# Cross-attention and mixture of experts: value-fold pieces and unread products in TensorE's setup, one VectorE operation at the end of even bodies, and spare tiles that name their own tokens

## The chip, the cores and the metric

One Trainium2 chip, one core of it. The metric is the device time of one execution in microseconds (us). Each of the medians below is of several executions; the profile is of one.

## The reference

The input `x` is 4 batches of 1024 tokens of 256 numbers, the context 4 times 77 rows of 192. Two layers, each added to its input:

```
def attention(x, context):            # on layernorm(x)
    q = x @ Wq; k = context @ Wk; v = context @ Wv      # 8 heads of 64
    attn = softmax(einsum('bhsd,bhld->bhsl', q, k) * 64 ** -0.5)
    return einsum('bhsl,bhld->bhsd', attn, v) @ Wo + bo
def ffn(x):                           # on layernorm(x)
    logits = x @ gate                 # 8 experts
    w, idx = top_k(logits, 2); w = softmax(w)
    return sum over the 2 chosen experts e of w_e * ((silu(x @ w0[e]) * (x @ w1[e])) @ wo[e])
x = x + attention(layernorm(x), ctx); x = x + ffn(layernorm(x))
```

## The kernel before

**Setup.** The weights of attention are folded: `A` (16 jobs, per head and half of the 256) is the product of query and key weights, and `B` (per batch 5 pieces of 128 key rows; 20 jobs) that of value and output weights, gate included. TensorE's jobs stand in one list: `ctxT`, `kT`, `wqT`, `vT`, `woT`, `mean`, then `woG` (the job at index `GATE_AT`) and `bo`, then `A` (up to `B_AT`), then the first piece of `B` of each batch (`HEADS`, 4 jobs), then the rest of each batch (`batch(b)`, 4 jobs each). A job writes a PSUM bank; ScalarE copies it out (`take`) and VectorE takes the low half of it (`lower`), and only then may the next job of that bank begin (`gone(n)` waits for it). `HEADS` and `batch` share three banks, so the fourth of `HEADS` waits for the first to be lowered. On TensorE `make(range(B_AT))` is followed by `gone(B_AT - 1)`, a wait for the last job of `A` to be copied and lowered, and then by the bodies; `making` says after which body which pieces of `B` are made. On VectorE the four `HEADS` are lowered (L791) after body -2, whose first operation is `xT_lo` of tile 0.

**Attention.** 32 tiles of 128 tokens go through a software pipeline: `attend` calls `body(i)` of each engine for i = -4 to 37, written out for i under 12 and from 28 on, and as a hardware loop of four bodies in between. `live(c)` is work on tile i + c. Two tiles make a pair: what `pair(4)` to `pair(7)` enclose (layernorm, top 2 of the gate, rank among the rows of an expert, scatter of the rows) runs once in two bodies, `pair(4)` and `pair(6)` in even bodies, `pair(5)` and `pair(7)` in odd ones. Each engine runs its instructions in the order of the text and waits on semaphores. The names in the order of one even body: ScalarE makes `xT_hi` (L656), VectorE `xT_lo` (L851), then `ve` (L858), from which GpSimd makes `r2` by a power (L521), and VectorE `rows` (L878), the indices (L886), with `r2` the chain `nt`, `rstd2`, `lead` (L899 to L914), then `rtot` (L923), `x` (L928), the maxima `top` (L953) and from them `bias` (L957), for which ScalarE's eight exponentials of the next tile wait (L666). GpSimd multiplies `prob` by `rtot` (L543).

**Expert weights.** During the bodies ScalarE rounds the experts' weights to f16, a quarter of an expert each body (`w_hi`, L685), and VectorE takes the remainder one body later (`w_lo`, L890); when it is done SP may load the next expert's part into `stage`.

**Experts.** Rows of an expert are padded to tiles of 128. The program has room for 71 tiles (`NF`); with these inputs the experts get 1132, 1087, 979, 781, 915, 921, 1548 and 829 rows, which makes 69 tiles, and the last two of the 71 are spare: their rows are zeros. Every tile ends in an indirect DMA of GpSimd that adds 128 rows into `out` (L570), at the tokens which each row's note names. Rows of padding and all rows of spare tiles name the 128 rows behind the output. `tab_new` holds 16 for a tile that must wait for the additions of the three tiles before it to have landed, because it may name the same tokens, and 0 otherwise; it is 16 where the expert changes and for every spare tile.

Of the kernel before, what the change touches and what calls it, by code (L numbers as in the profile page):

```python
# [5 lines left out]
P = 128  # L6


def xattn_moe(nc, x_in, ctx_in, wq_in, wk_in, wv_in, wo_in, bo_in, gate_in, w0_in, w1_in, w2_in, out):
    f32, f16 = mybir.dt.float32, mybir.dt.float16  # L10
    i32, u32 = mybir.dt.int32, mybir.dt.uint32
# [7 lines left out]
    E, _, F = w0_in.shape  # L19
# [41 lines left out]
    with stack:  # L61
# [152 lines left out]
        other, differs = (prob[0:1, 1, 3 * NL + E * E + n * NL:3 * NL + E * E + (n + 1) * NL] for n in range(2))  # L214
# [164 lines left out]
        def _(sp):  # L379
# [56 lines left out]
            def attend_body(i, q, live, pair, part):  # L436
                body(i, q, live, pair, part)
                if isinstance(i, int) and i == TAIL - 1:
                    first_loads()
# [3 lines left out]
            def all_rows():  # L443
                sp.wait_ge(s["table_ready"], 1)
                sp.wait_ge(s["pad_filled"], 16 * E)
                sp.wait_ge(s["spare_filled"], 16 * (NF - SURE + 1))
                for n in range(2):
                    sp.wait_ge(scattered[n], 16 * 2 * TOPK * NW // 2)
                sp.sem_inc(s["rows_complete"], 1)
# [27 lines left out]
        def _(pool):  # L477
# [98 lines left out]
            def attend_body(i, q, live, pair, part):  # L576
                body(i, q, live, pair, part)

                if isinstance(i, int) and i == TAIL + 3:
                    pool.wait_ge(s["early_table"], 1)  # L580
                    pool.wait_ge(s["x1_stored"], 16 * NT)
                    pool.wait_ge(s["spare_filled"], 16 * (NF - SURE + 1))
# [178 lines left out]
        def _(dve):  # L761
# [83 lines left out]

            def body(i, q, live, pair, part):
# [40 lines left out]
                if part(-1):  # L887
                    ex, quarter = part(-1)
                    dve.wait_ge(s["w_hi_ready"], ex * 4 + (quarter + 1))
                    v.scalar_tensor_tensor(one(w_lo, ex * 4 + quarter), stage[:, quarter * WPART:(quarter + 1) * WPART], SW,  # L890
                                           one(w_hi, ex * 4 + quarter), ALU.mult, ALU.subtract).then_inc(s["w_lo_ready"], 1)
# [71 lines left out]
                if pair(5):  # L963
# [6 lines left out]
                    with nc.allow_low_precision(reason="one of the summands is not 0, a whole number below 2^24"):  # L970
                        v.tensor_reduce(row_at[:, wp, :, :], row_ch[:, wp, :, :, :], AX.X, ALU.add).then_inc(s["rows_ready"], 1)

# [76 lines left out]
            def late_steps(n):  # L1049
# [25 lines left out]
                elif n == 4:  # L1075
                    v.tensor_scalar(other[:, :], eid[:, :], float(E), 16.0, ALU.is_equal, ALU.mult)
# [10 lines left out]
                else:  # L1087
# [3 lines left out]
                    v.scalar_tensor_tensor(tab_new[:, NE:NF], differs[:, :], 16.0, other[:, :], ALU.mult, ALU.max).then_inc(s["new_table"], 1)  # L1091
# [15 lines left out]
        def _(pe):  # L1107
# [25 lines left out]
            def make(ns):  # L1133
                for n in ns:
                    what, m, k = jobs[n]
                    if what not in begun:
# [54 lines left out]
            making = {-3: [*HEADS, *batch(0)], -1: batch(1), 0: [*batch(2), *batch(3)]}  # L1191
# [140 lines left out]
```

## Time and profile before

| what | us |
|---|---|
| three runs, median | 528.32 |
| three runs, lowest and highest | 526.95, 528.89 |
| the profiled execution, its own time | 530.2 |
| its span in the profile | 528.4 |
| busy: TensorE, ScalarE, VectorE, GpSimd | 480.6, 303.5, 295.1, 267.9 |

The span has four stages: setup up to about 42 us, attention up to about 216, a change-over up to about 240, and the experts, in which TensorE is busy for 99% of the time, to 517; behind that only the last additions run. The profile names engines PE (TensorE), PEld (its weight loads), ACT (ScalarE), DVE (VectorE), POOL (GpSimd) and SP (SyncE), and L12 is line 12 of the kernel. In brackets behind a row stands the idle time of the engine just before it and what ended it; a wait for several semaphores is put down to one of them. PE's clock is given as a share of 2.4 GHz; 0.50 is the level of 1.2 GHz.

### The profile page before, as it was taken

What the parts mean: (1) busy time and instruction counts of PE and PEld (TensorE: products, weight loads), DVE (VectorE), ACT (ScalarE), POOL (GpSimd) and SP (SyncE); (2) the same over time, 40 slices, a digit from 0 to 9 for tenths busy, and PEclk for the clock granted to TensorE, in tenths of its full rate; (3) what the DMA queues carried; (4) which work ended last, traced back from release to release, by engine and by line L of the source; (5) the groups of instructions that cost most, each with busy time, mean ns of one, the idle gap of its engine ahead of it and who ended that gap; (6) DMA issues with size and microseconds to landing.
All of it is one profiled execution on the core that took longest, in us unless ns stands there. A gap on an engine that the chain in (4) does not pass through costs nothing.

```text
span 528.4 us, 12718 instructions
## 1 busy us (share of the span) xinstructions
PE 480.6 (91%) x2931; PEld 316.1 (60%) x2932; DVE 295.1 (56%) x989; ACT 303.5 (57%) x949; POOL 267.9 (51%) x280
## 2 busy tenths in 40 slices
PE   8789999899989998789989999999999999999970
PEld 4557777777767776545555555665655565565650
DVE  1876689989999899874533333333333333333320
ACT  3557999899989997554334344444344444343430
POOL 9000138888888888767343433443433433433432
PEclk9869999999999999989999999999999999999997
DMA  8930134454353543368997978888888978888871
GB/s 245 326 109 1 56 105 143 153 164 158 119 171 133 172 147 109 107 162 142 205 149 119 132 115 136 144 133 131 129 130 132 147 121 136 130 125 134 143 106 21
DMA packets 159038, 71.86 MB, mean 136 GB/s; under 512 B 127980, under 2 KB 152225, under 8 KB 159009
## 3 DMA queue, kind: packets, MB, share of 16 engines
q1 hardware_dynamic: 134785, 52.66, 43.7%
q0 software_dynamic: 13424, 18.23, 20.3%
q10 hardware_dynamic: 10800, 0.63, 1.5%
q8 instruction: 12, 0.20, 0.2%
q14 instruction: 17, 0.14, 0.1%
HBM read 18.93 MB, written 24.63 MB: 82 GB/s over the span
## 4 chain that ended last, share of the span: by engine, by line
PE 44%; DVE 17%; ACT 12%; issue 10%; DMA 9%; SPq 6%; DVEq 0%; POOLq 0%; ACTq 0%; POOL 0%
PE ps L1116 13%; PE ps L1118 13%; PE ps L1117 13%; ACT prob L666 7%; DMA a_hi<-stage 5%; DMA out<-x,note 4%; DVE top L953 2%; SPq L463 2%; DVE w_lo L890 2%; SPq L423 2%; SPq L329 2%; DVE x L928 1%; PE ps L1159 1%; PE ps L1158 1%; DVE stage L976 1%
## 5 line engine op out<-in xcount | busy, mean ns | idle before, releaser
L1116 PE MATMUL ps<-w_hi,a_hi 128*128 x568 | 186.0, 327 | 11.9 <-DMA a_hi<-stage 8.9
L570 POOL DMA_INDIRECT out<-x,note x71 | 110.7, 1560 | 168.4 <-DMA out<-x,note 83.5
L1117 PE MATMUL ps<-w_lo,a_hi 128*128 x568 | 185.8, 327 | 0.0
L1118 PE MATMUL ps<-w_hi,a_hi 128*128 x568 | 185.6, 327 | 0.0
L976 DVE SCALAR_TENSOR_TENSOR stage<-ps,stage 128x512 f32<-128x512 f32 x71 | 49.1, 691 | 125.9 <-PE ps L1118 115.0
L710 ACT ACTIVATE stage<-stage 128x512 f16<-128x512 f32 x71 | 44.7, 629 | 97.5 <-DVE stage L976 92.7
L1200 PE MATMUL ps<-b_all,pT 128*128 128x264 f32 (+1 forms) x320 | 78.9, 394 | 15.4 <-DVE logit L930 14.0
L666 ACT ACTIVATE prob<-ps,bias 128x77 f32<-128x77 f32 x256 | 79.7, 359 | 15.7 <-DVE bias L957 15.6
L1116 PEld LDWEIGHTS ps<-w_hi,a_hi 128*128 128x128 f16 x568 | 55.7, 98 | 54.4 <-issue 19.6
L980 DVE TENSOR_TENSOR stage<-stage 128x512 f16<-128x512 f32 x71 | 49.2, 693 | 51.6 <-ACT stage L710 51.6
L1118 PEld LDWEIGHTS ps<-w_hi,a_hi 128*128 128x128 f16 x568 | 55.8, 98 | 36.9 <-issue 0.6
L1117 PEld LDWEIGHTS ps<-w_lo,a_hi 128*128 128x128 f16 x568 | 55.7, 98 | 35.2 <-issue 0.3
L705 ACT ACTIVATE stage<-ps 128x512 f32<-128x512 f32 x71 | 42.4, 597 | 58.5 <-PE ps L1118 51.7
L1200 PEld LDWEIGHTS ps<-b_all,pT 128*128 128x128 f32 x320 | 58.3, 190 | 29.5 <-issue 15.0
L513 POOL DMA_INDIRECT expert_rows<-rows,row_at x64 | 66.3, 1036 | 17.5 <-issue 15.0
L543 POOL TENSOR_TENSOR prob<-prob,rtot 128x616 f32<-128x616 f32 x32 | 39.1, 1221 | 58.4 <-DVE rtot L923 56.9
L666 ACT ACTIVATION_READ_ACCUMULATOR prob<-ps,bias 128x1 f32 x256 | 61.6, 240 | 0.0
L747 ACT ACTIVATE x<-ps,note 128x256 f32<-128x256 f32 x71 | 33.6, 474 | 12.8 <-PE ps L1118 12.1
L1116 PE MATMUL ps<-a_hi,xT_hi 128*128 (+2 forms) x128 | 37.8, 296 | 0.0
L1118 PE MATMUL ps<-a_hi,xT_lo 128*128 (+2 forms) x128 | 37.8, 295 | 0.0
L1117 PE MATMUL ps<-a_lo,xT_hi 128*128 (+2 forms) x128 | 37.8, 295 | 0.0
L890 DVE SCALAR_TENSOR_TENSOR w_lo<-stage,w_hi 128x768 f16<-128x768 f32 (+1 forms) x32 | 30.3, 947 | 0.6 <-PE ps L1118 0.6
(204 smaller groups left out, 615.7 us busy)
## 6 DMA issues: line engine op xcount, KB each, us to landing
stage<-in_L_ffn_w_kernel SPq DMA_DIRECT2D x16, 512.0 KB, 3.6
x<-in_x SPq DMA_DIRECT2D x4, 1024.0 KB, 11.0
stage<-in_L_ffn_wo_kernel SPq DMA_DIRECT2D x8, 512.0 KB, 3.3
out<-x SPq DMA_DIRECT2D x32, 128.0 KB
expert_rows<-pad SPq DMA_DIRECT2D x11, 136.0 KB, 5.9
a_hi<-expert_rows SPq DMA_TRANSPOSE x71
a_hi<-stage SPq DMA_TRANSPOSE x71, 3.3
note<-expert_rows ACTq DMA_DIRECT2D x71, 1.0 KB, 2.3
```

What stands on the lines that cost most here:

```text
L513: nc.gpsimd.indirect_dma_start(xg[:, :], bass.IndirectOffsetOnAxis(ap=row_at[:, wp, tile, k:k + 1], axis=0), rows[:, wp, tile, :], None).t ...
L570: nc.gpsimd.indirect_dma_start(out[:, :], bass.IndirectOffsetOnAxis(ap=note_u[:, sl, 1:2], axis=0), yo[:, sl, :], None, compute_op=ALU.add ...
L666: last = nc.scalar.activation(prob[:, sl, h * L:(h + 1) * L], ps[:, BS + 2 * sl + b, at:at + L], ACT.Exp, bias=bias[:, sl, h:h + 1], scale ...
L705: nc.scalar.activation(silu, ps[:, FA + sl, :], ACT.Silu, scale=1.0 / SW).then_inc(s["silu_ready"], 1)
L710: nc.scalar.activation(halves[:, sl, 0:F], hid[:, sl, :], ACT.Copy).then_inc(s["hhi_ready"], 1)
L890: v.scalar_tensor_tensor(one(w_lo, ex * 4 + quarter), stage[:, quarter * WPART:(quarter + 1) * WPART], SW, one(w_hi, ex * 4 + quarter), AL ...
L976: v.scalar_tensor_tensor(hid[:, sl, :], ps[:, FB + sl, :], SH / SW, silu, ALU.mult, ALU.mult).then_inc(s["hid_ready"], 1)
L980: v.tensor_tensor(halves[:, sl, F:2 * F], hid[:, sl, :], halves[:, sl, 0:F], ALU.subtract).then_inc(s["hlo_ready"], 1)
L1116: mm(dst, hi, w_hi_, start=first, stop=False)
L1117: mm(dst, hi, w_lo_, start=False, stop=False)
L1118: return mm(dst, lo, w_hi_, start=False, stop=final)
L1200: last = mm(ps[:, BY, 0:DX], pT[:, sl, c * P:(c + 1) * P], b_all[:, bass.ds(b, 1), c, :].rearrange("p a n -> p (a n)"), start=(c == 0), st ...
```

## The change

1. Ahead of `woG`, TensorE makes nine products of `ones` of 512 columns into that job's bank, which nobody reads.
2. The first three of `HEADS` are made after body -4, ahead of the transposition of tile 0 in body -3; the fourth and `batch(0)` stay behind it.
3. VectorE's `w_lo` goes to the end of the body where i is even; in odd bodies it stays.
4. SP waits after body 0 for the filling of the spare rows and then writes 896 token numbers into the last column of the spare tiles' rows, by one more DMA. A spare tile's row so names a token of its own (with weight 0), and `tab_new` is 16 only where the expert changes: for the first spare tile, not for the second. The operation that made `other` goes.

```
+                if isinstance(i, int) and i == 0:
+                    sp.wait_ge(s["spare_filled"], 16 * (NF - SURE + 1))
+                        sp.dma_start(xg_flat[SPARE * ROW:ROWS * ROW].rearrange("(n p c) -> p n c", p=P, c=ROW)[:, :, ROW - 1:ROW].bitcast(i32),
+                                     token[:, 0:NF - SURE].unsqueeze(2)).then_inc(s["spare_filled"], 16)
...
-                if part(-1):
-                    ex, quarter = part(-1)
-                    dve.wait_ge(s["w_hi_ready"], ex * 4 + (quarter + 1))
-                    v.scalar_tensor_tensor(one(w_lo, ex * 4 + quarter), stage[:, quarter * WPART:(quarter + 1) * WPART], SW,
-                                           one(w_hi, ex * 4 + quarter), ALU.mult, ALU.subtract).then_inc(s["w_lo_ready"], 1)
+                if q % 2 == 1 and part(-1):
+                    lower_weights(*part(-1))
...
+                if q % 2 == 0 and part(-1):
+                    lower_weights(*part(-1))
...
-                    v.tensor_scalar(other[:, :], eid[:, :], float(E), 16.0, ALU.is_equal, ALU.mult)
...
-                    v.scalar_tensor_tensor(tab_new[:, NE:NF], differs[:, :], 16.0, other[:, :], ALU.mult, ALU.max).then_inc(s["new_table"], 1)
+                    v.tensor_scalar(tab_new[:, NE:NF], differs[:, :], 16.0, None, ALU.mult).then_inc(s["new_table"], 1)
...
+                    if n == GATE_AT:
+                        gone(n - 8)
+                        for _ in range(9):
+                            mm(ps[:, bank_of[n], :], ones[:, :], ones[:, :].unsqueeze(1).to_broadcast([P, 512 // P, P]), start=True, stop=True)
...
-            making = {-3: [*HEADS, *batch(0)], -1: batch(1), 0: [*batch(2), *batch(3)]}
+            making = {-4: HEADS[:3], -3: [*HEADS[3:], *batch(0)], -1: batch(1), 0: [*batch(2), *batch(3)]}
```

`lower_weights` holds the two lines that stood in the body. The two waits for `spare_filled` count one DMA more.

On TensorE, where the setup passes into the bodies, the rows before (the first is the last product of `A`, those of 128x264 are pieces of `HEADS`, `ident,xn` is the transposition of tile 0):

```order
L1118 MATMUL ps<-w_hi,w_lo 128x308
L1244 MATMUL ps<-ident,xn 128x128 [waits gate_lo,xn_ready,setup_lo,setup_copied]
L1244 MATMUL ps<-ident,xn 128x128
L1116 MATMUL ps<-w_hi,w_lo 128x264 [waits setup_lo,setup_copied,wo_lo_ready]
L1117 MATMUL ps<-w_hi,w_lo 128x264
L1118 MATMUL ps<-w_hi,w_lo 128x264
```

And after, with the second and third piece between the two parts of this fence left out:

```order
L1128 MATMUL ps<-w_hi,w_lo 128x308
L1126 MATMUL ps<-w_hi,w_lo 128x264 [waits setup_lo,setup_copied,wo_lo_ready,gate_lo]
...
L1259 MATMUL ps<-ident,xn 128x128 [waits xn_ready]
L1259 MATMUL ps<-ident,xn 128x128
L1126 MATMUL ps<-w_hi,w_lo 128x264 [waits setup_lo]
```

The three pieces stand behind the wait for the last of `A` (`setup_lo`, `setup_copied`), which used to stand at the transposition; the fourth piece, with its wait for the first to be lowered, now follows directly on the transposition.

On VectorE in an even body, from the indices to the next body's first operation, before:

```order
L886 MAX_INDEX arg<-max,logit 128x8
L890 SCALAR_TENSOR_TENSOR w_lo<-stage,w_hi 128x768 [waits w_hi_ready]
L895 CAST arg<-arg 128x4 [waits arg8_ready]
L899 SCALAR_TENSOR_TENSOR nt<-r,ve 128x2 [waits r2_ready]
...
L957 TENSOR_SCALAR bias<-top 128x8 [waits e_ready,max_ready]
L962 BN_AGGR mv<-stats 128x2 [waits st_ready]
L851 TENSOR_TENSOR xT_lo<-ps,xT_hi 128x256 [waits scores_ready,xhi_ready]
```

And after:

```order
L897 MAX_INDEX arg<-max,logit 128x8
L903 CAST arg<-arg 128x4 [waits arg8_ready]
L907 SCALAR_TENSOR_TENSOR nt<-r,ve 128x2 [waits r2_ready]
...
L965 TENSOR_SCALAR bias<-top 128x8 [waits e_ready,max_ready]
L970 BN_AGGR mv<-stats 128x2 [waits st_ready]
L854 SCALAR_TENSOR_TENSOR w_lo<-stage,w_hi 128x768 [waits w_hi_ready]
L862 TENSOR_TENSOR xT_lo<-ps,xT_hi 128x256 [waits scores_ready,xhi_ready]
```

`w_lo` has passed the wait for `r2`, the maxima and `bias`, and stands right ahead of the next body's `xT_lo`.

## Rows read from the trace of the kernel before

**Rows 1.** Stretches: us, then busy us of PE, PEld, DVE, ACT, POOL; clock.
```profile
84.00:200.00 116.00, 107.28 (x678) 83.59 (x676) 105.67 (x479) 106.89 (x460) 99.91 (x120) 1.00 0.45 151
...
40.00:50.00 10.00, 9.68 (x82) 7.82 (x80) 5.24 (x17) 7.30 (x29) 0.68 (x1) 1.00 0.01 2
```

**Rows 2.** Waits from 84 to 200 us: us in total, times, longest.
```profile
ACT prob L666 <- DVE bias L957: 9.7, 12, 1.1
...
DVE rtot L923 <- ACT prob L666: 6.2, 11, 0.6
DVE xT_lo L851 <- ACT xT_hi L656: 2.0, 5, 0.5
POOL r L521 <- DVE ve L858: 2.4, 9, 0.4
```

**Rows 3.** Timeline of DVE, one even body: start, us, instruction.
```profile
154.12 0.69 DVE L878 TENSOR_TENSOR rows<-xn,rows 128x512 f16<-128x512 f32 x1
...
155.06 0.94 DVE L890 SCALAR_TENSOR_TENSOR w_lo<-stage,w_hi 128x768 f32 x1
155.92 0.19 DVE L895 CAST arg<-arg 128x4 f32<-128x4 uint32 x1
156.02 0.15 DVE L899 SCALAR_TENSOR_TENSOR nt<-r,ve 128x2 f32<-128x2 f32 x1
```

**Rows 4.** Timeline of ACT: the exponentials behind that body's bias.
```profile
158.85 0.33 ACT L666 ACTIVATE prob<-ps,bias 128x77 f32<-128x77 f32 x1 [1.10 <-DVE bias L957]
```

**Rows 5.** Timeline of POOL: the same body, and the bodies behind tile 31.
```profile
154.10 1.29 POOL L521 TENSOR_TENSOR r<-ve,minus_half 128x2 f32<-128x2 f32 x1 [0.45 <-DVE ve L858]
155.35 0.73 POOL L525 COPY rows<-token 128x16 int32 x1
...
220.02 0.72 POOL L521 TENSOR_TENSOR r<-ve,minus_half 128x2 f32<-128x2 f32 x1
...
230.06 0.19 POOL L525 COPY rows<-token 128x16 int32<-128x16 int32 x1
```

**Rows 6.** Timeline of POOL: additions into out, the last two among them.
```profile
492.71 1.55 POOL L570 DMA_INDIRECT out<-x,note  x1 [0.77 <-issue]
...
516.79 1.55 POOL L570 DMA_INDIRECT out<-x,note  x1 [3.04 <-DMA out<-x,note]
521.43 1.55 POOL L570 DMA_INDIRECT out<-x,note  x1 [3.09 <-DMA out<-x,note]
```

**Rows 7.** Timeline of ACT: the last tile's result.
```profile
516.36 0.47 ACT L747 ACTIVATE x<-ps,note 128x256 f32<-128x256 f32 x1 [3.38 <-PE ps L1118]
```

**Rows 8.** Timeline of PE in the setup.
```profile
19.57 0.51 PE L1165 MATMUL ps<-w_hi 128*128 128x8 f32 x4
22.05 3.32 PE L1169 MATMUL ps<-w_hi 128*128 128x8 f32 x16 [1.97 <-issue]
...
26.23 1.21 PE L1173 MATMUL ps<-w_hi 1*128 1x264 f32 x2 [0.68 <-ACT w_hi L626]
...
35.56 0.41 PE L1244 MATMUL ps<-ident,xn 128*128 128x128 f32 x2 [2.11 <-ACT xn L679]
```

**Rows 9.** Stretches of PE alone: us, busy us, clock.
```profile
35.90:39.30 3.40, 3.40 (x17) 0.51 0.00 0
39.40:41.30 1.90, 1.90 (x19) 1.00 0.00 0
```

**Rows 10.** Timeline of DVE in the setup.
```profile
25.93 0.19 DVE L789 SCALAR_TENSOR_TENSOR w_hi<-ps,w_hi 128x32 f16<-128x32 f32 x1 [0.37 <-ACT w_hi L626]
...
29.59 5.88 DVE L781 SCALAR_TENSOR_TENSOR a_lo<-ps,a_hi 128x308 f16<-128x308 f32 x15 [0.29 <-ACT a_hi L621]
...
36.69 0.40 DVE L851 TENSOR_TENSOR xT_lo<-ps,xT_hi 128x256 f16<-128x256 f32 x1
37.02 0.81 DVE L791 SCALAR_TENSOR_TENSOR b_all<-ps,w_hi 128x264 f32<-128x264 f32 x2
```

**Rows 11.** Timeline of ACT: the copy of tile 0's transposition.
```profile
36.01 0.38 ACT L656 ACTIVATE xT_hi<-ps 128x256 f16<-128x256 f32 x1 [0.50 <-PE ps L1244]
```

More of the change, by code:

```diff
@@ L213, in xattn_moe @@
         eid, rowj, spare = (prob[0:1, 1, n * NL:(n + 1) * NL] for n in range(3))
-        other, differs = (prob[0:1, 1, 3 * NL + E * E + n * NL:3 * NL + E * E + (n + 1) * NL] for n in range(2))
+        differs = prob[0:1, 1, 3 * NL + E * E:4 * NL + E * E]
         ps = stack.enter_context(nc.psum_tensor("ps", [P, 8, 512], f32))
@@ L437, in attend_body @@
                 body(i, q, live, pair, part)
+                if isinstance(i, int) and i == 0:
+                    sp.wait_ge(s["spare_filled"], 16 * (NF - SURE + 1))
+                    with nc.allow_non_contiguous_dma(reason="896 numbers, once"):
+                        sp.dma_start(xg_flat[SPARE * ROW:ROWS * ROW].rearrange("(n p c) -> p n c", p=P, c=ROW)[:, :, ROW - 1:ROW].bitcast(i32),
+                                     token[:, 0:NF - SURE].unsqueeze(2)).then_inc(s["spare_filled"], 16)
                 if isinstance(i, int) and i == TAIL - 1:
@@ L445, in all_rows @@
                 sp.wait_ge(s["pad_filled"], 16 * E)
-                sp.wait_ge(s["spare_filled"], 16 * (NF - SURE + 1))
+                sp.wait_ge(s["spare_filled"], 16 * (NF - SURE + 2))
                 for n in range(2):
@@ L581, in attend_body @@
                     pool.wait_ge(s["x1_stored"], 16 * NT)
-                    pool.wait_ge(s["spare_filled"], 16 * (NF - SURE + 1))
+                    pool.wait_ge(s["spare_filled"], 16 * (NF - SURE + 2))
                     first.update(entries(mybir.EngineType.Pool, tab_new, 0, 2, 0, 0, 16, waited=True))
@@ L844, in _, with lower_weights @@
             stats(range(TX, TX + 4))
+            def lower_weights(ex, quarter):
+                dve.wait_ge(s["w_hi_ready"], ex * 4 + (quarter + 1))
+                v.scalar_tensor_tensor(one(w_lo, ex * 4 + quarter), stage[:, quarter * WPART:(quarter + 1) * WPART], SW,
+                                       one(w_hi, ex * 4 + quarter), ALU.mult, ALU.subtract).then_inc(s["w_lo_ready"], 1)
             def body(i, q, live, pair, part):
```

## The prediction

> **What bounds the kernel now.** I read the page's chain first, then a table of stretches, then the timelines of the stretches that the change touches. The experts are bound by TensorE, and nothing of the change lies on its work there. So three places count: the setup, the attention stage and the tail.
>
> In the attention stage four engines are nearly full: of 116 us TensorE works 107, VectorE 106, ScalarE 107, GpSimd 100 [rows 1]. That is a ring, in which each waits a little for another, and the busy shares don't say which arc is longest. The waits do: ScalarE lost 9.7 us in 12 waits for `bias`, VectorE 6.2 in 11 waits for the exponentials and 2.0 for `xT_hi`, GpSimd 2.4 for `ve` [rows 2]. The reader should see the alternation: once per pair of bodies ScalarE stands for VectorE (1.10 us at 158.85 [rows 4]), and in the next body VectorE stands for ScalarE. On the arc before `bias` lies `w_lo`, 0.86 us from its start to the next operation's [rows 3], whose result nobody needs there. A pair of bodies takes 10.5 to 10.9 us.
>
> In the tail the last two additions each wait for the one before to land: 516.79 and 521.43 [rows 6], though the last result is ready at 516.83 [rows 7].
>
> **Part 3, w_lo at the end of even bodies.** Taking 0.86 us off the arc doesn't give 0.86. The next operation but one needs `r2`, and GpSimd's power ends at 154.10 + 1.29 = 155.39 [rows 5], while `nt` began at 156.02 [rows 3]. So `nt` can come to about 155.44: 0.58 earlier, and a wait of about 0.3 us is the new thing here. `bias` and ScalarE's exponentials follow it by the same 0.58; ScalarE is free from 158.85 - 1.10 = 157.75 [rows 4], so it can take it. Then `w_lo` stands ahead of the odd body's `xT_lo`. VectorE reaches that body's `rtot` 0.86 - 0.58 = 0.28 later than it would, but it stood 0.57 there for ScalarE (the mean of [rows 2] is 6.2 / 11 = 0.56), so it leaves 0.29 earlier. Where the following even body waits for `xT_hi` (5 of 11 pairs, 0.4 us each [rows 2]) the pair gains ScalarE's 0.58, where it doesn't, VectorE's 0.29. The mean, 5 of 11 at 0.58 and 6 of 11 at 0.29, is 0.42.
>
> GpSimd must allow that. It is in order too, and the only idle time of weight in its round is the wait for `ve`: if nothing in it shrinks, all 11 pairs can give no more than those 2.4 us [rows 2]. But something should shrink. Its copy of the tokens (L525) takes 0.73 us at 155.35, beside `w_lo`, and ends 0.1 behind it; where no `w_lo` runs it takes 0.19. The power takes 1.29 beside `rows` (L878) and 0.72 where it starts behind it [rows 3, 5]. So GpSimd's copy is held by `w_lo`, for 0.54 us in a pair, and the move frees it. At its new place, at about 158.2, `w_lo` meets a scatter's issue, not a multiplication. The Trainium skill (SBUF — State Buffer, "Who interferes with whom") states this as a rule: a VectorE instruction with two inputs in SBUF contends with a GpSimd instruction that reads SBUF. The trace agrees with it, by the 0.73 against 0.19. By that rule GpSimd's bound is relieved; without it the part would stay near 2.4.
>
> I take 0.42 for each of the 11 pairs between 84 and 200 us, 4.6 us, and 0.8 for the two even bodies before, in which ScalarE waited as well and GpSimd has more room: **5.4 us off**. After 200 us VectorE is without waits and the order in a body doesn't matter. Bounds: 2.4 off (GpSimd unrelieved) and 8.2 off (all of VectorE's waits, 6.2 + 2.0). The weights' loads, which SP starts when `w_lo` is done, start some 3 us later and have two bodies, 10 us, to land in.
>
> **Part 4, the spare tiles.** Tile 69 is the first spare one and keeps its wait: 516.79. Tile 70 has its result at 516.83 and waits no more. An issue takes 1.55, and where one followed without a wait the idle time ahead was 0.77 [rows 6]: 516.79 + 2.32 = 519.11 against 521.43, **2.3 us off**. Bounds: 3.1 off if it follows at once, 1.2 off if the two additions, now in flight together, slow each other's landing. The added DMA and SP's wait for the spare rows stand behind body 0, when SP's next work is two bodies off and the DMA engines are nearly idle; I price them at nothing, and at 1 us if the store of the first tile should be late. `other` goes from a stage in which VectorE has time: nothing.
>
> **Parts 1 and 2, the setup.** The nine unread products start when the last small product before is done, at 20.1 [rows 8]. At the higher clock nine of 512 columns take about 1.9 us, since those of the experts' stage follow each other by 0.22; they just fill the 1.97 us ahead of `woG` and delay it by 0.1 at most. The clock fell behind that gap; it should now stay up for a while, and `woG`'s 3.3 us of small products then take some 2.1 (0.51 for 4 at full clock against 3.32 for 16 [rows 8]). But VectorE lowers `woG` at 25.93 after a wait of only 0.37 [rows 10], so `bo` and `A` start just 0.37 earlier, or up to 1.4 if the clock is still up for `bo` and the first of `A`. From there VectorE paces `A` (15 operations in 5.88, without a gap [rows 10]), whatever TensorE does. I take 0.6 off.
>
> The moved pieces don't fill what they seem to. The 2.11 us ahead of the transposition at 35.56 are put down to `xn` [rows 8], but VectorE's last `a_lo` ends at 29.59 + 5.88 = 35.47, and TensorE waits for that too. The order shows the three pieces behind this wait. So they start at 35.5 and push the transposition back, and the fourth piece, which used to have three pieces of cover, now has to wait: copy 0.38 [rows 11], `xT_lo` about 0.4, first `b_all` 0.42 [rows 10], with the hand-overs about **1.25 us** of idle TensorE that were not there. TensorE ran without a gap from 35.6 to 41.3, and it sets the pace there, so this is paid.
>
> The clock adds to it: it was at half from 35.9 to 39.3 and rose in the midst of unbroken work [rows 9]. With a gap in that work it should rise later. 24 products that then run at 0.22 instead of 0.11 cost up to 2.6; if it rises as before, nothing. I take 0.7. Setup together: 1.25 + 0.7 - 0.6 = **1.3 us on**; bounds 0.5 off to 3.5 on.
>
> **Sum.** -5.4 - 2.3 + 1.3 = -6.4. The profiled execution of before took 530.2 us (span 528.4 and 1.8 around it), 1.9 over the median of the runs, 528.3; so a profiled 523.8, and a median of 521.9.
>
> **Rivals.** (a) GpSimd stays the bound: the copy doesn't shrink, or the scatters grow by as much where `w_lo` now lies beside them (for it: it has hardly idle time to give; against: 0.73 and 0.19 [rows 5]). -2.4 - 2.3 + 1.3: 524.9. Chance 0.20. (b) All waits of VectorE go and the setup costs nothing, because the unread products keep the clock up through `A`: -8.2 - 2.3 - 0.5: 517.3, with all between that and 519. Chance 0.14. (c) A new wait takes the old one's place in the pairs: `r2` or the indices arrive later than reckoned, or `w_lo` pushes `xT_lo` and with it the scores; part 3 gives nothing: 528.3 - 2.3 + 1.3 = 527.3. For it: VectorE has 10 of 116 us to spare [rows 1]. Chance 0.12. (d) The other side: the gap behind the transposition, and those after it, keep TensorE at the lower level through 40 to 50 us. It works 9.68 us there at the higher one [rows 1], which would take as much again: 521.9 + 9.7 = 531.6. It decides against the kernel once more than 6.4 us of TensorE's work at the higher level have turned into the lower. Against it: the clock rose at 39.3 in unbroken work [rows 9], and most of this stretch is such work. Chance 0.04. The forecast has 0.50.
>
> **How the numbers follow.** A measurement of this kernel can tell 0.5% from no change, 2.6 us, so faster means under 525.7. Nearly all of the forecast's chance, that of (b) and, as its time lies just within, six tenths of (a)'s lie there: 0.48 + 0.14 + 0.12 = 0.74. Slower is (d): 0.04. The rest, 0.22, is the same. The range runs from 518.0, which leaves out half of (b), to 526.8, which leaves out (c) mostly and (d).
>
> **What would show it.** Right: `w_lo` behind `bias`; ScalarE's waits for `bias` fall from 9.7 to under 5 us, a short wait of VectorE for `r2` appears, GpSimd's copy takes 0.2; the pair takes some 10.3 us; the last addition starts some 2.3 us behind the one before; an idle 1.2 us of TensorE stands ahead of the fourth piece of `HEADS`, and tile 1's transposition comes no earlier than 41. Wrong: pairs of 10.6 us and a copy of 0.7 would mean (a); a clock at half beyond 43 us would mean (d); a transposition of tile 0 at once behind the pieces, with no gap before the fourth, would undo my reading of the setup.

## The result, and the profile after

| what | before | after |
|---|---|---|
| median of 20 runs each, us | 530.13 | 524.49 |
| lowest, highest | 526.95, 536.98 | 521.16, 531.05 |
| the profiled execution, its own time | 530.2 | 522.97 |
| its span in the profile | 528.4 | 521.0 |

The ratio of after to before is 0.990, with a 95% interval of 0.987 to 0.993: 1.0% faster. The ratios of this document go by the fast executions of each kernel, while the medians and the highest values also hold the slow ones. The profiles differ by 7.4 us, and a table of marks shows where. A mark is a start on one engine that both profiles have.

| mark | before | after | moved |
|---|---|---|---|
| VectorE's `rtot` in the body of tile 0, which ends the setup | 49.03 | 50.97 | +1.94 |
| `rtot` in the body of tile 3 | 65.96 | 67.73 | +1.77 |
| `rtot` in the body of tile 29 | 205.86 | 203.54 | -2.32 |
| ScalarE's last result of the experts | 516.36 | 512.32 | -4.04 |
| GpSimd's last addition | 521.43 | 513.99 | -7.44 |

Between tiles 3 and 29, 13 pairs of bodies, before took 139.90 us and after 135.81. All kernels of this study are compared by that stretch: TensorE's clock is 1.00 in it in all fourteen profiles. How far two profiles of the same instructions differ in it can be read from the kernels whose attention stage is that of before (139.25, 139.90, 139.96 and 140.39) and from those whose attention stage is that of after (135.73 to 135.81). So a few tenths mean something between kernels of after's kind, and a comparison with before is good to about 0.6.

**The attention stage.** The stretch of 84 to 195 us, with the busy time of PE, PEld, DVE, ACT and POOL, and the waits from 84 to 200 us, which answer to [rows 1, 2]:

```profile
84.00:195.00 111.00, 105.19 (x663) 82.31 (x662) 105.17 (x467) 105.46 (x453) 95.99 (x117) 1.00 0.49 158
```

```profile
ACT prob L672 <- DVE bias L965: 7.2, 11, 1.8
...
DVE xT_lo L862 <- issue: 1.3, 3, 0.4
POOL r L527 <- DVE ve L869: 1.0, 3, 0.4
```

VectorE's 6.2 us of waits for the exponentials are gone, ScalarE's for `bias` fell by 2.5, and GpSimd's for `ve` from 2.4 to 1.0. The timeline of VectorE, a pair of bodies in the loop, answers to [rows 3]; its next even body begins at 162.80:

```profile
152.38 0.42 DVE L862 TENSOR_TENSOR xT_lo<-ps,xT_hi 128x256 f16<-128x256 f32 x1 [0.42 <-issue]
...
153.86 0.16 DVE L897 FIND_INDEX8 arg<-max,logit 128x8 uint32<-128x8 f32 x1
154.06 0.17 DVE L903 CAST arg<-arg 128x4 f32<-128x4 uint32 x1
154.30 0.16 DVE L907 SCALAR_TENSOR_TENSOR nt<-r,ve 128x2 f32<-128x2 f32 x1
...
156.95 0.16 DVE L965 TENSOR_SCALAR bias<-top 128x8 f32<-128x8 f32 x1
...
157.33 0.96 DVE L854 SCALAR_TENSOR_TENSOR w_lo<-stage,w_hi 128x768 f32 x1
158.21 0.42 DVE L862 TENSOR_TENSOR xT_lo<-ps,xT_hi 128x256 f16<-128x256 f32 x1
...
159.19 0.95 DVE L854 SCALAR_TENSOR_TENSOR w_lo<-stage,w_hi 128x768 f32 x1
160.05 0.20 DVE L931 RECIPROCAL rtot<-tot 128x8 f32<-128x8 f32 x1
...
161.26 0.80 DVE L961 TENSOR_REDUCE top<-ps 128x8 f32<-128x616 f32 x1
...
162.80 0.42 DVE L862 TENSOR_TENSOR xT_lo<-ps,xT_hi 128x256 f16<-128x256 f32 x1
```

No idle stretch is listed from 152.38 to 162.80: one operation follows another. But there are slivers too short for the list. From the last search for the indices to the conversion it is 0.20 us from start to start, and 0.24 from there to `nt`. Before, the conversion and `nt` followed what was ahead of them by 0.86, `w_lo`'s own length, and 0.10 [rows 3]. The 0.24 is the wait for `r2` that was forecast: GpSimd's power ends at 152.97 + 1.29 = 154.26 (its row stands below), and `nt` starts at 154.30. In all 11 pairs from 84 to 200 us `nt` starts 0.03 or 0.04 us behind the end of the power; in before it started 0.63 behind it.

The sum of the pair, from one even body's `xT_lo` to the next one's, is 10.65 before (153.50 to 164.15) and 10.42 after. VectorE's wait at the odd body's `rtot` took 0.65 with what surrounds it and is gone. Back came 0.12 ahead of the conversion, 0.14 ahead of `nt`, 0.11 around `w_lo`'s new place, and 0.16 ahead of `top` in the odd body (in the pair before, the same place is listed as a wait of 0.17 for TensorE's product); 0.11 more was saved behind that. -0.65 + 0.12 + 0.14 + 0.11 + 0.16 - 0.11 = -0.23.

One idle time of VectorE did not go. Before, three of the five waits put down to `xT_hi` stand 21 us apart, once per round of the hardware loop (0.45 at 131.99, 0.42 at 153.50, 0.40 at 174.94). After, the same three are there, 0.45, 0.42 and 0.40, at 131.30, 152.38 and 173.40, now with no releaser named, and ScalarE's `xT_hi` is long done by then. The row of DVE is from before, that of ACT from after:

```profile
153.50 0.42 DVE L851 TENSOR_TENSOR xT_lo<-ps,xT_hi 128x256 f16<-128x256 f32 x1 [0.42 <-ACT xT_hi L656]
```

```profile
151.36 0.37 ACT L662 ACTIVATE xT_hi<-ps 128x256 f16<-128x256 f32 x1
```

In after `xT_hi` ends at 151.73 and `xT_lo` begins at 152.38, 0.65 later. So this time comes with the turn of the loop and not from ScalarE, and the move of `w_lo` could not win it.

GpSimd's timeline of the same stretch answers to [rows 5]:

```profile
146.02 1.05 POOL L519 DMA_INDIRECT expert_rows<-rows,row_at  x1 [0.16 <-issue]
147.38 0.99 POOL L519 DMA_INDIRECT expert_rows<-rows,row_at  x1 [0.30 <-issue]
148.67 1.52 POOL L519 DMA_INDIRECT expert_rows<-rows,row_at  x1 [0.30 <-issue]
...
152.97 1.29 POOL L527 TENSOR_TENSOR r<-ve,minus_half 128x2 f32<-128x2 f32 x1 [0.35 <-DVE ve L869]
154.23 0.19 POOL L531 COPY rows<-token 128x16 int32 x1
```

The copy fell from 0.73 to 0.19, as forecast. The third scatter of the pair grew from 0.96 to 1.52, as rival (a) had it: it began at 148.67, inside a `w_lo` that ran from 148.41 to 149.36.

**The setup.** The timeline of PE, answering to [rows 8], and a stretch of PE with the clock, answering to [rows 9]:

```profile
22.04 1.92 PE L1184 MATMUL ps<-w_hi 128*128 128x8 f32 x16
...
25.88 1.21 PE L1188 MATMUL ps<-w_hi 1*128 1x264 f32 x2 [1.74 <-issue]
...
35.22 0.27 PE L1126 MATMUL ps<-w_hi,w_lo 128*128 128x264 f16 x1 [1.96 <-DVE a_lo L787]
...
36.49 0.63 PE L1259 MATMUL ps<-ident,xn 128*128 128x128 f32 x2
38.40 0.40 PE L1126 MATMUL ps<-w_hi,w_lo 128*128 128x264 f16 x1 [1.27 <-DVE b_all L797]
...
43.23 0.38 PE L1259 MATMUL ps<-ident,xn 128*128 128x128 f32 x2
```

```profile
35.90:42.60 6.70, 5.43 (x27) 0.50 0.00 0
```

The three pieces start at 35.22, behind the wait for `a_lo`, and the fourth has its gap of 1.27 us. The clock stays at 0.50 from 35.9 to 42.6; before it rose at 39.3.

**The tail.** The timeline of POOL, answering to [rows 6], and of ACT, answering to [rows 7]:

```profile
512.14 1.55 POOL L576 DMA_INDIRECT out<-x,note  x1 [3.26 <-DMA out<-x,note]
513.99 1.55 POOL L576 DMA_INDIRECT out<-x,note  x1 [0.30 <-issue]
```

```profile
512.32 0.47 ACT L753 ACTIVATE x<-ps,note 128x256 f32<-128x256 f32 x1 [4.19 <-PE ps L1128]
```

The last addition starts 1.85 us behind the one before it, not 4.64.

### The profile page after: what moved, and what is told of

Same layout as the page of the kernel before. It is cut to its first block, busy times and chain, and to the rows that moved or that the text cites. A ratio compares the mean times of both kernels' runs of the same rounds, so it can differ in the third digit from the quotient of the medians.

```text
span 521.0 us, 12737 instructions
## 1 busy us (share of the span) xinstructions
PE 481.3 (92%) x2940; PEld 315.6 (61%) x2941; DVE 295.3 (57%) x988; ACT 303.8 (58%) x949; POOL 263.3 (51%) x280
## 4 chain that ended last, share of the span: by engine, by line
PE 44%; POOL 15%; issue 12%; DMA 8%; SPq 7%; DVE 7%; ACT 6%; POOLq 1%; ACTq 0%; DVEq 0%
PE ps L1126 13%; PE ps L1127 13%; PE ps L1128 13%; POOL expert_rows L519 8%; DMA a_hi<-stage 3%; POOL prob L549 3%; DMA out<-x,note 3%; SPq L469 2%; ACT prob L672 2%; SPq L423 2%; POOL r L527 2%; SPq L329 2%; DVE a_lo L787 1%; PE ps L1174 1%; PE ps L1173 1%
## 5 line engine op out<-in xcount | busy, mean ns | idle before, releaser
L519 POOL DMA_INDIRECT expert_rows<-rows,row_at x64 | 70.9, 1108 | 17.5 <-issue 15.0
L672 ACT ACTIVATION_READ_ACCUMULATOR prob<-ps,bias 128x1 f32 x256 | 58.2, 228 | 0.0
```

Source lines behind the costliest of these rows:

```text
L519: nc.gpsimd.indirect_dma_start(xg[:, :], bass.IndirectOffsetOnAxis(ap=row_at[:, wp, tile, k:k + 1], axis=0), rows[:, wp, tile, :], None).t ...
L672: last = nc.scalar.activation(prob[:, sl, h * L:(h + 1) * L], ps[:, BS + 2 * sl + b, at:at + L], ACT.Exp, bias=bias[:, sl, h:h + 1], scale ...
```

## The experiments

**The setup's products alone.** The kernel before with

```
+                    if n == GATE_AT:
+                        gone(n - 8)
+                        for _ in range(9):
+                            mm(ps[:, bank_of[n], :], ones[:, :], ...)
```

> The kernel before with the nine unread products alone. My theory: they keep TensorE's clock up behind 22 us, so the 16 small products of woG take 1.9 to 2.1 us instead of 3.3, but VectorE sets when woG is lowered, so bo and A begin only 0.35 us earlier and the clock falls again ahead of them. The third tile's transposition comes 0.3 to 0.4 us earlier than before; the time is the same within 0.5 us. Rival (the products keep the clock up through A and the first pieces of B): 1.5 to 3 us off, and a clock of 1.00 from 26 to 40 us.

Measured: 528.44, ratio 0.998 (0.995 to 1.002). `woG` takes 1.92 us instead of 3.32, but TensorE idles for 1.74 us again ahead of `bo`, and from `bo` on the clock is down, as in after.

The first `rtot` comes at 48.45, 0.58 earlier, of which 0.22 were there ahead of the products (the small products start at 19.35, not 19.57). That leaves 0.36, near the 0.37 of VectorE's wait in [rows 10]. Later profiles don't bear it out: two kernels below have the same setup, products and all, and their first `rtot` comes at 48.97 and 49.07, while the four profiles without products or moved pieces have it at 49.03 to 49.08. So the products are worth between nothing and 0.6 us, and no run shows which.

**The moved pieces alone.** The kernel before with

```
-            making = {-3: [*HEADS, *batch(0)], ...}
+            making = {-4: HEADS[:3], -3: [*HEADS[3:], *batch(0)], ...}
```

> The kernel before with the three pieces of HEADS ahead of the first transposition alone. My theory: they start where the transposition stood (35.5 us), behind the wait for the last of A; 1.2 to 1.3 us of idle TensorE come ahead of the fourth piece, and the clock rises later than at 39.4, at 41 to 43 us. Tile 2's transposition and all behind it come 1.8 to 2.6 us later, and the time is about 2 us longer. Rival (the pieces fill a wait for xn): the first piece starts at 33.5 us, the transposition comes no later than before, and the time is the same or shorter.

Measured: 532.1, ratio 1.004 (1.001 to 1.007): slower. In its profiled execution the first products of the setup took 1.39 us where they usually take 0.79, so all of it lies 6.58 us later; distances within it are what can be compared. The timeline of PE:

```profile
41.80 0.27 PE L1116 MATMUL ps<-w_hi,w_lo 128*128 128x264 f16 x1 [2.48 <-DVE a_lo L781]
...
42.81 0.38 PE L1244 MATMUL ps<-ident,xn 128*128 128x128 f32 x2
44.46 0.40 PE L1116 MATMUL ps<-w_hi,w_lo 128*128 128x264 f16 x1 [1.27 <-DVE b_all L791]
```

The same order as in after, and the same 1.27. Less the 6.58, the first `rtot` is 0.81 later than before.

**w_lo at the end of even bodies alone.** The kernel before with

```
-                if part(-1):
+                if q % 2 == 1 and part(-1):
                     lower_weights(*part(-1))
...
+                if q % 2 == 0 and part(-1):      # last in the body
+                    lower_weights(*part(-1))
```

> The kernel before with w_lo at the end of even bodies alone. My theory: 4 us off between tiles 3 and 27 (pairs in the written-out bodies 10.1 us instead of 10.5, in the loop 10.5 instead of 10.7), the token copy 0.19 instead of 0.73, and GpSimd's third scatter of a pair 1.5 instead of 0.96. Rival (the ring gives all of VectorE's waits): pairs of 10.3 in the loop and 6 to 8 us off. Rival (the setup had hidden part of it): under 2 us off.

Measured: 525.22, ratio 0.991 (0.988 to 0.995). Tile 3 to 29 takes 135.74, 4.16 less than before and within 0.1 of after. Copy and third scatter are those of after, 0.19 and 1.53.

**The spare tiles' tokens alone.** The kernel before with part 4 of the change.

> The kernel before with the spare tiles' own tokens alone. My theory: the last addition starts 1.9 to 2.3 us behind the one before it instead of 4.6, the span ends 7.0 us behind its start as before, 2.3 to 2.8 us off, nothing else moves, and the added DMA lands while the DMA engines are idle. Rival (two additions in flight slow each other): under 1.5 us off.

Measured: 525.29, ratio 0.992 (0.990 to 0.995). Tile 3 to 29 takes 139.96, as before; only the tail is another. GpSimd's timeline:

```profile
515.89 1.55 POOL L576 DMA_INDIRECT out<-x,note  x1 [3.25 <-DMA out<-x,note]
517.75 1.55 POOL L576 DMA_INDIRECT out<-x,note  x1 [0.30 <-issue]
```

1.86 us from one to the other, 2.78 less than before. Of the nine profiles with this part seven have 1.85 or 1.86; two have 2.20 and 2.22. In these two the last tile's result came 0.7 us behind the start of the addition before it, in the seven at most 0.33 behind.

**After without the moved pieces.**

```
-            making = {-4: HEADS[:3], -3: [*HEADS[3:], *batch(0)], ...}
+            making = {-3: [*HEADS, *batch(0)], ...}
```

> The changed kernel with all four of HEADS behind the transposition of tile 0 again (part 2 undone, parts 1, 3 and 4 kept). Theory: part 2 costs what TensorE idles ahead of the fourth piece, 1.27 us, and the products of three pieces that stand ahead of the transposition at the lower clock. So the transposition of tile 0 comes at about 35.1, no idle time stands ahead of the fourth piece, rtot of the first tile comes at about 48.7 instead of 50.97, and the kernel's time is 1.5 to 2.3 us under that of the changed kernel (some 522.5 to 523 if that has 524.5). Rival, that the time of the setup was lost at the nine products or by chance of the execution: the first tile's rtot stays within 0.5 us of 50.97 and the time within 0.7 us of the changed kernel's.

Measured: 521.83, ratio 0.985 (0.980 to 0.990). The first `rtot` comes at 48.97, 2.00 earlier than in after, and the stretch of tile 3 to 29 is 135.73. The timeline of PE:

```profile
35.30 0.41 PE L1259 MATMUL ps<-ident,xn 128*128 128x128 f32 x2 [1.72 <-DVE a_lo L787]
```

```profile
35.90:42.00 6.10, 6.03 (x40) 0.72 0.00 0
```

In the second view, PE's stretch, TensorE has no gap and the clock is back from 39.8. The same setup in a combination below has its first `rtot` at 49.07, and the two other profiles with after's setup have it at 51.13 and 50.63. So by the marks part 2 costs the kernel about 2 us, and parts 1, 3 and 4 are the better change; the intervals of the two ratios (0.980 to 0.990, and 0.987 to 0.993 of after) overlap, and the runs alone would not tell.

**The pieces ahead of the wait.** After with

```
             make(range(B_AT))
+            make(HEADS[:3])
             gone(B_AT - 1)
```

> The changed kernel with the three pieces of HEADS issued directly behind the last product of A, ahead of TensorE's wait for the last of A to be lowered; that wait then stands at the transposition. Theory: in the changed kernel the pieces stand behind that wait and so fill nothing; put ahead of it they run in TensorE's idle time before 35.5, the transposition of tile 0 is no later than in the kernel before (35.1 to 35.6), and the first tile's rtot comes at 48.5 to 49.0, 2 us earlier than in the changed kernel, even if some idle time ahead of the fourth piece stays. Time 1.5 to 2.5 us under the changed kernel's. Rival, that the three pieces cannot start earlier because they wait for the last bank or for the weights anyway: the same 50.97 and no difference in time. Second rival, that ScalarE's and VectorE's work on the pieces gets in the way of the last of A and of the first tile's xT_hi and xT_lo: a transposition at 36 or later, and half of the gain or less.

Measured: 522.93, ratio 0.987 (0.982 to 0.992). Its profiled execution began as that of the pieces alone did, 6.6 us late, and at a clock record of 1.00 in those first 20 us, not at half, as a later expectation has it. Its first `rtot` comes at 52.94, or 46.3 with the 6.6 taken off, but with another history of the clock (1.00 from 38 us on). Later runs with the same setup tell more, below.

**w_lo of odd bodies elsewhere.** After with

```
+                if q % 2 == 1 and part(-1):
+                    lower_weights(*part(-1))
                 if pair(5):                      # xn2
...
-                if q % 2 == 1 and part(-1):
-                    lower_weights(*part(-1))
```

> The changed kernel with w_lo of odd bodies directly behind xT_lo, ahead of everything else of the body, instead of behind the indices. What is to be told apart is what made the third scatter of each pair grow from 0.96 to 1.5 us, by which GpSimd fills the whole 10.49 us of a pair in the loop. Theory A, GpSimd's issue of a scatter is slowed by a w_lo that runs beside it (it started at 148.67, w_lo ran from 148.41 to 149.36): with w_lo elsewhere the third scatter takes 0.96 again, or another operation of GpSimd that now stands beside w_lo grows instead; if none does, a pair takes 10.1 to 10.3 us in the loop and the time falls by 2 to 3 us. Theory B, the scatter takes 1.5 for its own reasons once it starts earlier: it stays 1.5, pairs stay at 10.49 and the time is the same within 0.7 us. Against both, w_lo ahead of the body's other work could delay ve and so GpSimd by 0.86 us: then pairs take longer than 10.49 and the time rises by 1 to 4 us.

Measured: 522.44, ratio 0.985 (0.980 to 0.990), an interval that overlaps that of after, and a profile that shows no gain: tile 3 to 29 takes 135.50, 0.3 less. GpSimd's timeline:

```profile
148.65 0.96 POOL L519 DMA_INDIRECT expert_rows<-rows,row_at  x1 [0.31 <-issue]
...
152.92 1.29 POOL L527 TENSOR_TENSOR r<-ve,minus_half 128x2 f32<-128x2 f32 x1 [0.89 <-DVE ve L869]
```

The scatter is back at 0.96, so theory A is right about its cause. Its second half failed: pairs of 10.1 to 10.3 us did not follow. The half microsecond turned into a longer wait for `ve`, 0.89 instead of 0.35. GpSimd was full in after without its load being the bound; rival (a) had the mechanism and not the consequence.

**w_lo behind lead.** The kernel before with `w_lo` of every body moved past `nt`, `rstd2` and `lead`, to right ahead of `rtot`.

> The kernel before with w_lo of every body placed behind lead and ahead of rtot: it leaves the neighbourhood of GpSimd's copy of the tokens but stays on VectorE's way to bias. Theory, what part 3 gave came from the way to bias being shorter: the copy takes 0.2 instead of 0.73, but the way keeps its 0.86 us and gets the wait for r2 besides, so the time stays within 1 us of the kernel before (or is slightly above). Rival, what part 3 gave came from GpSimd, whose copy is no longer held: then this kernel gains as much as part 3 alone did, 4 to 5 us, and the pairs in the loop take 10.5 us instead of 10.72.

Measured: 532.12, ratio 1.007 (1.003 to 1.011). The copy takes 0.19, and tile 3 to 29 takes 143.25, 3.35 more than before. The freed copy by itself is worth nothing. That it got slower by 0.26 us in a pair, more than either theory said, is the second clue. The theory had named the wait for `r2` and left it without a size. `nt` now starts 1.58 us behind `ve` instead of 2.17 and `w_lo`'s 0.86 come behind it: 1.58 + 0.86 - 2.17 = 0.27. What sets the 1.58 is the power, which ends at 101.31 + 1.29 = 102.60, 0.03 ahead of `nt`. So in before `w_lo` stood on the way to `bias` with all its length but covered 0.27 us of this wait, and part 3 could win 0.59 of the 0.86 there. The timelines of VectorE and of GpSimd, which waits for `rtot` now:

```profile
102.39 0.17 DVE L890 CAST arg<-arg 128x4 f32<-128x4 uint32 x1
102.63 0.16 DVE L894 SCALAR_TENSOR_TENSOR nt<-r,ve 128x2 f32<-128x2 f32 x1
```

```profile
101.31 1.29 POOL L521 TENSOR_TENSOR r<-ve,minus_half 128x2 f32<-128x2 f32 x1 [0.20 <-DVE ve L858]
...
104.53 1.22 POOL L543 TENSOR_TENSOR prob<-prob,rtot 128x616 f32<-128x616 f32 x1 [1.00 <-DVE rtot L923]
```

**One more operation of VectorE.** If VectorE's row of operations is the bound in after, more of it costs its full length. After with

```
+                    if q % 2 == 1:
+                        v.tensor_tensor(xT_two[:, :], ps[:, BX, 0:D], xT_hi[:, sl, :], ALU.subtract)
                     v.tensor_tensor(xT_lo[:, sl, :], ...)
```

> The changed kernel with the subtraction of xT_lo made once more in every odd body, into a buffer of its own that nobody reads (0.34 us from its start to the next operation's). It is to tell what bounds a pair of bodies now. Theory, VectorE's own stream: between two even bodies' xT_lo of the changed kernel, 152.38 and 162.80, it has no idle stretch, so a pair grows by 0.3 to 0.35 us, from rtot of body 3 to that of body 29 (13 pairs) the changed kernel's 135.8 become 139.7 to 140.4, and the time is some 4.5 to 5.5 us above the changed kernel's. Rival A, GpSimd: VectorE then has room, the 135.8 stay within 1 us. Rival B, the ring through ScalarE is the longer one: less than half of the 0.34 shows, 136.8 to 138.

Measured: 526.43, ratio 0.997 (0.994 to 1.001), to 0.990 of after. Tile 3 to 29 takes 139.67, 3.86 more, or 0.30 a pair for an operation of 0.33 (148.93 to 149.26 in the timeline of VectorE):

```profile
148.93 0.41 DVE L864 TENSOR_TENSOR xT_two<-ps,xT_hi 128x256 f16<-128x256 f32 x1
149.26 0.41 DVE L865 TENSOR_TENSOR xT_lo<-ps,xT_hi 128x256 f16<-128x256 f32 x1
```

Nine tenths of it show. By the ratios it is 0.75% of 528, 4.0 us, over after, where 4.5 to 5.5 were expected. GpSimd's half microsecond above showed not at all, and here its third scatter grew to 1.86 us. VectorE's order of work, with the short waits in it, bounds the pair: its waits for ScalarE of 8.2 us from 84 to 200 us [rows 2] are gone in after, where 1.6 us of waits are listed, 1.3 of them the turns of the loop. The run doesn't exclude an arc that is as long: the added operation stands ahead of the odd body's `xT_lo`, and from there to `top`, which needs TensorE's scores, it is 3.05 us in after and here alike, so that arc would have taken up the 0.33 as well.

**Combinations.** First after with both edits, `HEADS` behind the transposition and `w_lo` of odd bodies first:

> The changed kernel with two edits: all four of HEADS behind the transposition again, and w_lo of odd bodies directly behind xT_lo. The first gave its 2 us by itself (first rtot at 48.97), the second freed 0.5 us of GpSimd in each pair and gave no time. Theory, VectorE's stream bounds the pairs: together they are worth what the first is, a first rtot at 48.9 to 49.2, pairs of 10.49 in the loop, 521.5 to 522.5 us. Rival, the freed 0.5 us of GpSimd shows in the median after all: 520 us or less.

Measured: 521.18, ratio 0.988 (0.983 to 0.992), first `rtot` at 49.07, tile 3 to 29 in 135.54: by the marks the first edit's gain alone, as the theory had it. Then the same with three of `HEADS` ahead of the wait:

> As the run before it in this set, but with three of HEADS directly behind the last product of A, ahead of the wait for its lowering. The profiled execution of the kernel with that edit alone had the clock at half in the first 20 us, so what it is worth was not to be read. Theory: the pieces fill idle time of TensorE, and the gap ahead of the fourth, 1.3 to 1.5 us, stays; so where the clock starts high the transposition of tile 0 comes at 35.1 to 35.6 and the first rtot at 48.3 to 49.2, and the time is within 1 us of the run with all of HEADS behind the transposition, or up to 0.7 us under it. Rival, the gap costs what it cost in the changed kernel: a first rtot at 50 or later, and 1.5 to 2 us more.

Measured: 519.17, ratio 0.985 (0.981 to 0.990), first `rtot` at 47.52. The timeline of PE:

```profile
34.02 0.27 PE L1126 MATMUL ps<-w_hi,w_lo 128*128 128x264 f16 x1 [0.89 <-DVE a_lo L787]
...
35.13 0.41 PE L1260 MATMUL ps<-ident,xn 128*128 128x128 f32 x2
37.06 0.29 PE L1126 MATMUL ps<-w_hi,w_lo 128*128 128x264 f16 x1 [1.52 <-DVE b_all L797]
```

The pieces now lie in TensorE's idle time and the transposition comes 1.36 us earlier than in after (36.49). The gap ahead of the fourth piece is still there, 1.52.

Last the same, and `rows` of VectorE, with `share`, behind the searches:

```
                     for n in range(2):
                         v.max_index(arg8[:, wp, n, :], ...)
+                if pair(6):
+                    v.reciprocal(share[...], one_e[...])
+                    v.tensor_tensor(parts(wp)[:, :, D:2 * D], xn2[...], parts(wp)[:, :, 0:D], ALU.subtract)
                 if pair(4):                      # the conversion of arg, nt, ...
```

> As the run before it, with VectorE's operation rows (0.60 us to the next one's start) moved behind the two searches for the indices. In the changed kernel small gaps stand behind the searches, 0.11 us ahead of the conversion of arg and 0.14 ahead of nt, which w_lo used to cover. Theory, VectorE's stream with these gaps bounds a pair: rows now covers the first of them and part of the second, and a pair shortens by 0.1 to 0.25 us, to 10.25 to 10.4 in the loop, 1.5 to 3 us off in all. Rival A, nt waits for GpSimd's power anyway, 1.58 us behind ve: the gap moves ahead of nt and nothing is gained (within 0.7 us). Rival B, the searches now wait for the maxima, which rows used to cover: the pair gets longer by 0.1 to 0.2.

Measured: 518.79, ratio 0.985 (0.980 to 0.990), which the runs don't tell from the 519.17 ahead of it. The marks do: tile 3 to 29 takes 133.99 instead of 135.56, 0.12 a pair. The timelines of VectorE and GpSimd:

```profile
150.58 0.67 DVE L901 TENSOR_TENSOR rows<-xn,rows 128x512 f16<-128x512 f32 x1
151.17 0.16 DVE L905 CAST arg<-arg 128x4 f32<-128x4 uint32 x1
151.24 0.15 DVE L909 SCALAR_TENSOR_TENSOR nt<-r,ve 128x2 f32<-128x2 f32 x1
```

```profile
150.03 0.72 POOL L527 TENSOR_TENSOR r<-ve,minus_half 128x2 f32<-128x2 f32 x1 [0.91 <-DVE ve L869]
```

`nt` follows the conversion by 0.07 instead of 0.24, and `ve` by 1.46 instead of 1.58: the 0.12 of the pair. The edit did two things at once. `rows` now covers the hand-over behind the searches, and GpSimd's power, which took up to 1.29 us beside `rows`, takes 0.72 without it and is done at 150.75, 0.49 ahead of `nt`. Rival A counted on the power's old length. Without the shorter power `nt` could not have come earlier, since it started 0.03 us behind its end. Rival B's gap is there too: the first search starts 0.24 behind `one_e`, where 0.06 to 0.08 is usual, and that took part of the gain back.

Its setup is the program of the run before, but the first `rtot` came at 49.08, 1.56 later. The stretches of 34 to 42 us, before this edit (all engines) and with it (PE):

```profile
34.00:42.00 8.00, 6.46 (x53) 4.94 (x54) 5.99 (x18) 4.20 (x11) 0.00 (x0) 1.00 0.01 0
```

```profile
34.00:42.00 8.00, 6.48 (x41) 0.79 0.00 0
```

One order of work and two histories of the clock, 1.00 and 0.79: that is the 1.56 us. And where the clock had the same history, in this run and in the one with all of `HEADS` behind the transposition (0.70 and 0.69 from 38 to 42 us), the first `rtot` is the same, 49.08 and 49.07. Across all profiles, from the start of the four small products ahead of `woG` (19.57 in [rows 8]) to the first `rtot` it is 29.3 to 29.5 us in the four kernels with before's setup, 29.1 to 29.2 with the products (three), 31.2 to 31.4 with after's setup (three), and 26.8, 28.1 and 29.2 with the early pieces. So the early pieces repair what the moved pieces cost. What they give beyond that came with another history of the clock in two profiles of three; whether by chance or because of the pieces, three profiles don't tell, and neither do the medians of the two combinations, whose intervals overlap.

## Why the prediction was right, and where it was off

It said 521.9, faster; the median is 524.49 and the ratio, applied to the 528.32 that it started from, gives 523.0 (0.9899 of it). The direction and the parts came out, with three terms mis-sized. By the steps:

- **Part 3, forecast 5.4 off.** By the marks 4.09 from tile 3 to 29 (4.16 alone). The first half of the step came out as written: `nt` follows `rows` (L878, now L889) by 1.31 us (152.99 to 154.30) instead of 1.90 [rows 3], 0.59 earlier where 0.58 was forecast, and `bias` with it, and `nt` starts 0.04 us behind the power's end, as the step had it. The second half mis-sized the gain of a pair: 0.42 forecast, 0.31 measured (4.09 / 13), and 0.23 in the pair summed up above. The gain was uneven: 0.48 a pair in the four written-out pairs behind tile 3, 0.24 in the nine behind them. It counted on 0.29 from VectorE there, and the slivers took a part. And it gave 5 of 11 pairs ScalarE's 0.58, on a wait for `xT_hi`: three of those five were the turn of the loop, which stayed, and VectorE has no room for so much: its own operations are 10.65 less 0.65, 10.0 us of a pair, and with the slivers more. That sum should have stood beside the arc as a second bound.
- **The copy of GpSimd and its rival.** Copy 0.73 to 0.19: right, and with it the rule of the Trainium skill (SBUF — State Buffer, "Who interferes with whom"). But the copy is not on the way to `bias`: freed alone it gave nothing. The power, 1.29 us beside `rows` and 0.72 without it, is. "A scatter's issue, not a multiplication" as harmless company for `w_lo` was wrong for the odd body: 0.96 to 1.52. The pairs don't feel it, since the run that undid it gained 0.3 us. Rival (a)'s number, 524.9, is nearest to the median of 524.49, while the 523.0 of the ratio is nearer to the forecast; its mechanism would have been a bound by GpSimd, which the runs exclude.
- **Part 4, forecast 2.3 off**: 2.79. The idle time between two additions was 0.30, not the 0.77 of the one row that I had; the additions in flight together did not slow each other measurably (the span ends 7.01 us behind the start of the last, 6.97 before).
- **Parts 1 and 2, forecast 1.3 on**: 1.94. Idle time ahead of the fourth piece 1.25, measured 1.27. Products 0.6 off, where the profiles show between nothing and 0.6. In after TensorE starts behind the wait for `a_lo` at 35.22 instead of 35.56 and reaches tile 1's transposition 8.01 us later instead of 5.72. Of these 2.29, 1.27 is the gap and 1.02 the clock, for which I took 0.7: it stayed at 0.50 up to 42.6. That the pieces stand behind the wait for `a_lo`, against the appearance of the row that named `xn`, held in both kernels. The two runs of parts alone sum to less, 0.81 less what the products gave, and not to 1.94, since the one with the pieces had its clock back sooner.
- **What no step spoke of.** Of the profiles' 7.4 us, 2.3 lie ahead of tile 29's `rtot` and 2.8 in the tail. The other 2.3 arose in between: before had its clock at 0.72 on average from 232 to 238 us, after at 1.00 (stretches of PE, below). No edit touches this stretch, and it varies: from tile 29's `rtot` to ScalarE's last result it took 310.50 in before, 306.82 in the kernel with the products alone, whose clock was 1.00 there, and 306.0 to 310.5 in the fourteen profiles, 308.78 in after. So I put it down to the single execution; the runs' ratio is 5.3 us of 528.3, and the steps' sum by the marks is 1.77 - 4.09 - 2.79 = -5.1.

```profile
232.00:238.00 6.00, 4.73 (x21) 0.72 0.79 189
```

```profile
232.00:238.00 6.00, 6.00 (x40) 1.00 0.88 175
```

Of the signs set out beforehand, that of ScalarE's wait under 5 us failed (7.2, 5.4 of it before 195 us), the pairs take 10.45 (135.81 / 13) and not 10.3, and the last addition starts 1.85 us behind the one before it and not 2.3; the wait for `r2` is there, too short to be listed; the others held. What stays open: how near the arcs through ScalarE and through TensorE's scores are as the next bound, since no run lengthened one of them without VectorE's row; which of the two effects of the last edit gave how much; and why the first products of an execution sometimes take 1.39 us.

## What to carry to other kernels

Where several engines are nearly full, take two bounds for a move: the arc that it shortens, and the plain sum of the operations of the engine on which it moves; the gain ends at the nearer. A long operation that is moved away uncovers the hand-overs and the waits that it stood over, so look what the next operation now starts right behind. Here it started right behind a small operation of GpSimd, which a VectorE operation beside it made longer. Moving that one, `rows`, gave 1.6 us, where freeing half a microsecond of GpSimd's load elsewhere gave 0.3. A wait that comes back once per round of a loop, whoever is named for it, may be the turn of the loop. And work is filler only if it stands ahead of the wait that it is to fill: the same three pieces cost 2 us behind the wait and nothing ahead of it.

## What the runs showed of the hardware

- A scatter's issue on GpSimd (L519) that begins inside VectorE's `w_lo`, an operation with two inputs in SBUF, ends 0.83 to 0.86 us behind the end of `w_lo` as long as at least 0.12 us of it are left: begun at 148.67 with `w_lo` from 148.41 to 149.36 it took 1.52, begun at 147.38 with `w_lo` from 146.56 to 147.52 it took 0.99. Begun ahead of `w_lo` it was mostly not held (1.05 at 146.02, 0.54 ahead), but it can be: in the kernel with one more operation of VectorE the third scatter began at 150.16, 0.08 ahead of `w_lo`, and took 1.86, again to 0.83 behind its end.
- GpSimd's power (L527) ended 1.54 us behind the start of `ve` whether it began 0.25 or 0.47 behind it (1.29 and 1.07 us long), with `rows` of VectorE beside it; with `rows` moved away it took 0.72.
- With the nine products the clock was at 1.00 through `woG`, and fell to 0.50 behind the next gap, 1.74 us ahead of `bo`. One and the same setup had 1.00 or 0.79 from 34 to 42 us, worth 1.56 us.
- Two of the fourteen profiled executions, those of the moved pieces alone and of the pieces ahead of the wait, ran the first matmuls of the setup (128x308, f32) in 1.39 us a pair instead of 0.79, with the clock's record at 1.00, and were 6.6 us late from there on.
